# A mixture-of-experts stage of GpSimd gathers and scatters by blocks of 128 rows instead of tiles of 256

### Which function is being tuned?

```python
x = x + _L0_xattn_ref(_layernorm(x), ctx_1024, ...)
# ffn, on _layernorm(x):
gate_logits = einsum('bsd,de->bse', x, gate_w) + gate_b
weights, indices = top_k(gate_logits, 2); weights = softmax(weights)
h = einsum('bsd,edh->ebsh', x, w1) + b1          # d 128, h 2 x 512
xh, gh = split(h, 2); act = silu(gh) * xh
out_e = einsum('ebsf,efd->ebsd', act, w2) + b2
x = x + sum(out_e[chosen two] * weights)
```

### What was edited?

GpSimd goes by blocks of 128 rows. The list is rounded up to blocks of 128 for each expert (at most 39 blocks), while the other engines still go by tiles of 256; the second half of an expert's last tile may then be the first block of the next expert's, which is not counted twice. The gathered blocks lie in a ring of 8, those to be scattered in a ring of 4, each with two semaphores by parity, which 18 small DMAs raise at the start. Nine gathers run ahead of the loop; GpSimd's register loads stand behind the fourth. GpSimd's loop takes a pair of blocks at a time: one list copy and one wait for y, whose count of tiles is worked out in registers from packed words (`where`), then scatter, gather, scatter, gather. The words come from a chain of small GpSimd operations between the counts and the lists. The tiny operations that took the waits are replaced by increments of a semaphore. VectorE works out its ring slots in registers, and writes y and x_now in two instructions each; it moves x of tile t+2 at the end of tile t.

```diff
--- before.py
+++ after.py
@@ -39,8 +39,12 @@
 XT = 256
 MAX_TILES = (CH * TOK - E) // XT + E
 HALVES = XT // P
-AHEAD = 3
-NCOL = HALVES * (MAX_TILES + AHEAD)
+MIN_BLOCKS, MAX_BLOCKS = CH * TOK // P, (CH * TOK - E) // P + E
+XSLOTS, YSLOTS = 8, 4
+AHEAD = XSLOTS + 1
+NCOL = MAX_BLOCKS + 10
+PARTS = TOK // P
+X_BASE, Y_BASE = 64, 80
 HOT_STARTS = (0, NT // 4, NT // 2, NT - NT // 4, NT - NT // 8)
 HOT_PARTS = tuple(zip(HOT_STARTS, HOT_STARTS[1:] + (NT,)))
 QUAD = D // 4
...
@@ -240,11 +252,12 @@
         by_choice = lambda ap: ap.rearrange("p (j t) a c -> p j t a c", j=CH)
         row = sb("row", [P, 6, NCOL])
 
-        lists_all = sb("lists_all", [P, MAX_TILES + 2 * AHEAD, 2, HALVES], I32)
-        taken, taken_a = sb("taken", [1, 2]), sb("taken_a", [1, 1])
-        lists_now = sb("lists_now", [P, 2, 2, HALVES], I32)
-
-        xg, y_sb = spec[:, 0], spec[:, 1]
+        lists_all = sb("lists_all", [P, NCOL + AHEAD, 2], I32)
+        taken_a = sb("taken_a", [1, 1])
+        lists_now = sb("lists_now", [P, 4, 2, 2], I32)
+
+        xg = spec[:].rearrange("p a s r n -> p (a s r) n")
+        y_sb = w1_spare[:, 0, 0:YSLOTS * D].rearrange("p (k d) -> p k d", d=D)
         xT_hi = sb("xT_hi", [P, XT], F32R)
         xT_lo = sb("xT_lo", [P, XT], F32R)
         act, silu = prod1, prod2
...
@@ -291,8 +304,9 @@
         gap_ready, gap_exp, rowsum_ready, counted, bounds_ready, hot_hi_ready, hot_p_ready, hot_c_ready, hots_ready, listed, rows_ready = (
             sem(n) for n in ("gap_ready", "gap_exp", "rowsum_ready", "counted", "bounds_ready", "hot_hi_ready", "hot_p_ready", "hot_c_ready", "hots_ready",
                              "listed", "rows_ready"))
-        gathered = [[sem(f"gathered{par}{h}") for h in range(HALVES)] for par in range(2)]
-        scattered = [[sem(f"scattered{par}{h}") for h in range(HALVES)] for par in range(2)]
+        gathered = [sem(f"gathered{r}") for r in range(2)]
+        scattered = [sem(f"scattered{r}") for r in range(2)]
+        where_ready, passed = sem("where_ready"), sem("passed")
         x_moved, xT_turned, xT_hi_ready, xT_ready, up_done, silu_ready, act_ready, down_done, y_ready = (
             sem(n) for n in ("x_moved", "xT_turned", "xT_hi_ready", "xT_ready", "up_done", "silu_ready", "act_ready", "down_done", "y_ready"))
         lists_taken = sem("lists_taken")
...
@@ -328,11 +342,10 @@
             sp.wait_ge(xn_out, 64)
             load_w1(3)
 
-            sp.wait_ge(bounds_ready, 1)
-            last = sp.value_load(bounds[0:1, E - 1:E], min_val=E, max_val=MAX_TILES)
-            for h in range(HALVES):
-                sp.wait_ge(scattered[0][h], ((last + 1) // 2) * 16 + 16)
-                sp.wait_ge(scattered[1][h], (last // 2) * 16 + 32)
+            sp.wait_ge(where_ready, 1)
+            count = sp.value_load(where[0:1, E + 3:E + 4], min_val=MIN_BLOCKS + 3, max_val=MAX_BLOCKS + 3)
+            for r in range(2):
+                sp.wait_ge(scattered[r], ((count + (4 - r)) // 2) * 16 + (Y_BASE - 48))
             sp.wait_ge(w1_ready, E)
             y_back = y_dram[0:CH * TOK].rearrange("(p t j) d -> p t j d", t=NT, j=CH)
             for c, (first, end) in enumerate(BACK):
...
@@ -704,15 +717,19 @@
             cp(rowsum[:], ranks[:, :, NT - 1]).then_inc(rowsum_ready, 1)
 
             v.wait_ge(counted, 1)
-            op(cp, ex[:, 0, :], bank[:, 3, E:2 * E])
-            op(tt, ex2[:], ex[:, 0, :].unsqueeze(2).to_broadcast([P, E, E]),
-               C("steps").unsqueeze(1).to_broadcast([P, E, E]), ALU.is_gt)
-            op(nc.vector.tensor_reduce, ex[:, 1, :], ex2[:], AX, ALU.add)
-            op(ts, ex[:, 1, :], ex[:, 1, :], 1.0, None, ALU.max)
-            op(nc.vector.tensor_tensor_scan, ex[:, 2, :], C("ones")[:, 0:E], ex[:, 1, :], 0.0, ALU.mult, ALU.add)
-            op(tt, ex[:, 3, :], ex[:, 2, :], ex[:, 1, :], ALU.subtract)
+            op(tt, ex2[:], bank[:, 3, E:2 * E].unsqueeze(2).to_broadcast([P, E, PARTS]),
+               C("steps").unsqueeze(1).to_broadcast([P, E, PARTS]), ALU.is_gt)
+            st.settle()
+            st.done(nc.vector.tensor_reduce(ex[:, 0, :], ex2[:, :, 0::2], AX, ALU.add))
+            st.done(nc.vector.tensor_reduce(ex[:, 1, :], ex2[:], AX, ALU.add))
+            op(ts, ex[:, 0:2, :], ex[:, 0:2, :], 1.0, None, ALU.max)
+            st.settle()
+            for i in range(2):
+                st.done(nc.vector.tensor_tensor_scan(ex[:, 2 + i, :], C("ones")[:, 0:E], ex[:, i, :], 0.0, ALU.mult, ALU.add))
+            st.settle()
             cp(bounds[:], ex[:, 2, :]).then_inc(bounds_ready, 1)
-            op(stt, ex[:, 4, :], ex[:, 3, :], float(XT), bank[:, 3, 0:E], ALU.mult, ALU.add)
+            st.done(tt(ex[:, 4, :], ex[:, 3, :], ex[:, 1, :], ALU.subtract))
+            op(stt, ex[:, 4, :], ex[:, 4, :], float(P), bank[:, 3, 0:E], ALU.mult, ALU.add)
             op(tt, slot_e[:], ranks[:], chosen[:], ALU.subtract)
             op(tt, slot_e[:], slot_e[:], ex[:, 4, :].unsqueeze(2).to_broadcast([P, E, NT]), ALU.add)
             st.settle()
...
@@ -749,42 +765,50 @@
             op(stt, row[:, 4, :], row[:, 0, :], float(-P), row[:, 3, :], ALU.add, ALU.add)
             st.done(stt(row[:, 1, :], bank[:, 7, NCOL:2 * NCOL], 0.0, C("dummy"), ALU.is_equal, ALU.mult))
             st.settle()
-            ts(lists_all[:, 0:MAX_TILES + AHEAD, 0, :], by_tile(row[:, 4, :]), 0.0, None, ALU.max).then_inc(rows_ready, 1)
+            ts(lists_all[:, 0:NCOL, 0], row[:, 4, :], 0.0, None, ALU.max).then_inc(rows_ready, 1)
             op(ts, row[:, 5, :], row[:, 5, :], float(NT), -1.0, ALU.mult, ALU.add)
             op(tt, row[:, 5, :], row[:, 5, :], bank[:, 7, NCOL:2 * NCOL], ALU.add)
             op(stt, row[:, 2, :], row[:, 3, :], (CH * NT - 1.0 / P) / CH, row[:, 5, :], ALU.mult, ALU.add)
             st.settle()
-            stt(lists_all[:, AHEAD:, 1, :], by_tile(row[:, 2, :]), float(CH), by_tile(row[:, 1, :]), ALU.mult, ALU.add).then_inc(rows_ready, 1)
+            stt(lists_all[:, AHEAD:, 1], row[:, 2, :], float(CH), row[:, 1, :], ALU.mult, ALU.add).then_inc(rows_ready, 1)
 
             def keep_xT(n):
 
                 v.wait_ge(xT_hi_ready, n + 1)
                 tt(xT_lo[:], bank[:, 4, 0:XT], xT_hi[:].bitcast(F32), ALU.subtract).then_inc(xT_ready, 1)
 
-            def move_x(n):
-
-
-                cp(x_now[:], xg[:, bass.ds(n % 2, 1)].rearrange("p o h d -> p (o h) d")).then_inc(x_moved, 1)
-
-
-            def end_of(e):
-                return v.value_load(bounds[0:1, e:e + 1], min_val=e + 1, max_val=MAX_TILES)
-
-            v.wait_ge(bounds_ready, 1)
-            ends = [end_of(0), end_of(1)]
+            def move_x(slots):
+
+                for h in range(HALVES):
+                    last = cp(x_now[:, h:h + 1, :], xg[:, bass.ds(slots[h], 1), :])
+                last.then_inc(x_moved, 1)
+
+            def place_of(e):
+
+                w = v.value_load(where[0:1, e:e + 1], min_val=0, max_val=64 ** 3 - 1)
+                return w % 32, (w // 32) % 16, w // 512
+
+            def crossed(e, t, n):
+
+                return sum(((t + (places[f][2] + (n - 1))) // 64 for f in range(e, min(e + n, E))), 0)
+
             v.wait_ge(w1_ready, 2)
             for e in range(2, 4):
                 low_part(e)
-            for h in range(HALVES):
-                v.wait_ge(gathered[0][h], 16)
-            move_x(0)
+            v.wait_ge(where_ready, 1)
+            places = [place_of(0)]
+            for r in range(2):
+                v.wait_ge(gathered[r], X_BASE + 16)
+            move_x([0, 1])
             keep_xT(0)
-            for h in range(HALVES):
-                v.wait_ge(gathered[1][h], 16)
-            move_x(1)
-            ends.append(end_of(2))
+            places += [place_of(1), place_of(2)]
+            for r in range(2):
+                v.wait_ge(gathered[r], X_BASE + 32)
+            one = 2 + (places[0][2] // 64) * (XSLOTS - 1)
+            move_x([one % XSLOTS, (one + 1) % XSLOTS])
             for e in range(E):
-                with v.Fori(ends[e - 1] if e else 0, ends[e]) as t:
+                end, back = places[e][0:2]
+                with v.Fori(places[e - 1][0] if e else 0, end) as t:
 
                     v.wait_ge(down_done, t + 1)
                     for c in range(FC):
@@ -792,22 +816,27 @@
                         stt(act[:, c, :], bank[:, c, 0:XT], b1_col[:, e * 2 * FC + c:e * 2 * FC + c + 1],
                             silu[:, c, :], ALU.add, ALU.mult).then_inc(act_ready, 1)
                     keep_xT(t + 1)
+                    first = 2 * t + back
+                    ahead = first + 4 + crossed(e, t, 2) * (XSLOTS - 1)
                     v.wait_ge(down_done, t + 2)
 
+                    for r in range(2):
+                        v.wait_ge(scattered[r], ((first + (1 - r)) // 2) * 16)
                     for h in range(HALVES):
-                        v.wait_ge(scattered[0][h], (t // 2) * 16 + 16)
-                        v.wait_ge(scattered[1][h], ((t + 1) // 2) * 16 + 16)
```

(183 more changed lines are left out.)

### What does the profiler show before the change?

The page is one execution under the profiler, slowest core; times in us unless marked ns, Lnnn a source line. Parts: engine busy times, 40 slices in busy tenths (PEclk is TensorE's granted clock), DMA queues, the critical chain, the costliest instruction groups (busy, mean ns, idle before and its releaser), DMA issues.

```text
span 241.3 us, 4816 instructions
## 1 busy us (share of the span) xinstructions
PE 191.8 (79%) x1454; PEld 176.6 (73%) x1454; DVE 153.5 (64%) x410; ACT 95.3 (40%) x230; POOL 129.5 (54%) x199
## 2 busy tenths in 40 slices
PE   7999999899999202969999997989887989896000
PEld 5998977799899201759999997979776988795000
DVE  3884696699896889656656753664465544454155
ACT  0373561111150596925435443333333333342052
POOL 0010161524666000376888888788888888878400
PEclk9986979999999755599999999999999999999555
DMA  6999700000000565011121112111211112233195
GB/s 207 282 343 348 220 3 0 0 0 3 0 0 19 175 174 175 11 46 44 44 44 54 44 44 44 44 45 52 48 45 33 54 46 43 50 46 52 49 362 148
DMA packets 14270, 20.74 MB, mean 86 GB/s; under 512 B 2672, under 2 KB 9360, under 8 KB 14224
## 3 DMA queue, kind: packets, MB, share of 16 engines
q1 hardware_dynamic: 9872, 14.06, 18.5%
q0 software_dynamic: 3008, 5.87, 10.3%
q10 hardware_dynamic: 1376, 0.64, 1.1%
HBM read 15.61 MB, written 4.95 MB: 85 GB/s over the span
## 4 chain that ended last, share of the span: by engine, by line
PE 36%; POOL 26%; DVE 13%; issue 12%; DMA 9%; POOLq 1%; ACT 1%; DVEq 1%; SPq 0%
POOL y_rows L902 13%; POOL spec L884 9%; DMA y_rows<-spec,lists_now 7%; PE bank L938 5%; PE bank L990 4%; PE bank L991 4%; PE bank L953 3%; PE bank L975 3%; POOL taken L879 2%; PE bank L1138 2%; PE bank L1010 2%; DMA xq<-y_rows 2%; PE bank L1007 2%; PE bank L1009 1%; DVE shared_a L739 1%
## 5 line engine op out<-in xcount | busy, mean ns | idle before, releaser
L468 ACT ACTIVATE prod<-bank,b_col 128x256 f32<-128x256 f32 x84 | 39.8, 474 | 64.4 <-PE bank L1128 64.4
L1124 PE MATMUL bank<-xT_hi,w_hi 128*128 128x256 f32 x168 | 48.9, 291 | 0.0
L1128 PE MATMUL bank<-xT_lo,w_hi 128*128 128x256 f32 x168 | 47.3, 281 | 0.0
L1125 PE MATMUL bank<-xT_hi,w_lo 128*128 128x256 f32 x168 | 47.1, 280 | 0.0
L902 POOL DMA_INDIRECT y_rows<-spec,lists_now x42 | 41.8, 994 | 9.7 <-issue 9.4
L1138 PE MATMUL bank<-w_sb,prod 128*128 128x128 f32 x336 | 42.3, 279 | 5.5 <-DVE prod L792 5.3
L1138 PEld LDWEIGHTS bank<-w_sb,prod 128*128 128x128 f32 x336 | 39.1, 192 | 8.4 <-DVE prod L792 8.1
L884 POOL DMA_INDIRECT spec<-xn_rows,lists_now x40 | 40.1, 1002 | 9.2 <-issue 7.7
L792 DVE SCALAR_TENSOR_TENSOR prod<-bank,b_col,prod 128x256 f32<-128x256 f32 x84 | 36.1, 478 | 7.1 <-ACT prod L468 4.5
L1124 PEld LDWEIGHTS bank<-xT_hi,w_hi 128*128 128x128 f32 x168 | 31.8, 189 | 0.1
L1125 PEld LDWEIGHTS bank<-xT_hi,w_lo 128*128 128x128 f32 x168 | 31.7, 189 | 0.0
(11 more groups left out here) (177 smaller groups left out, 342.9 us busy)
## 6 DMA issues: line engine op xcount, KB each, us to landing
xq<-in_L_ffn_w SPq DMA_DIRECT2D x2, 1024.0 KB, 4.8
xq<-y_rows SPq DMA_DIRECT2D x2, 640.0 KB, 5.0
xq<-in_x SPq DMA_DIRECT2D x2, 512.0 KB, 6.1
x_sb<-in_L_ffn_w SPq DMA_DIRECT2D x1, 1024.0 KB, 12.1
w_spare<-in_L_ffn_w SPq DMA_DIRECT2D x1, 1024.0 KB, 12.7
xn_rows<-xq SPq DMA_DIRECT2D x4, 256.0 KB, 2.3
xq<-y_rows SPq DMA_DIRECT2D x2, 384.0 KB, 4.7
const<-const_table SPq DMA_DIRECT2D x1, 675.0 KB, 10.2
```

Source lines behind the costliest of these rows:

```text
L468: nc.scalar.activation(silu[:, c, :], bank[:, c, XT:2 * XT], ACT.Silu, bias=b1_col[:, e * 2 * FC + FC + c:e * 2 * FC + FC + c + 1]).then_i ...
L1124: mm(dst, w1_hi[:, e, cols], xT_hi[:], start=True, stop=False)
L1125: mm(dst, w1_lo[:, e, cols], xT_hi[:], start=False, stop=False)
L1128: last = mm(dst, w1_hi[:, e, cols], xT_lo[:], start=False, stop=True)
```

### How long did it take before?

| what | value |
|---|---|
| time, median of 3 runs | 247.68 us (244.23 to 248.74) |
| the profiled execution: time, span | 243.09 us, 241.3 us |
| PE busy | 191.8 us (79%) |
| DVE busy | 153.5 us (64%) |
| POOL busy | 129.5 us (54%) |
| ACT busy | 95.3 us (40%) |

### What was predicted before the run?

The prediction took GpSimd's issuing of indirect DMAs as the bound. With the loop from about 113 us and 18.25 pairs making 101 to 108 us, the last scatter lands near 217 instead of 228; 10 us off gives 238 us, range 231 to 246.

### What happened to the run time?

Slower: a run takes 5.4% more time than it did.

| | before | after |
|---|---|---|
| time, median of 10 runs | 245.95 us (242.20 to 249.03) | 258.21 us (255.20 to 262.86) |
| ratio of the times | | 1.054 (95% interval 1.048 to 1.060) |
| profiled execution: time, span | 243.09 us, 241.3 us | 256.19 us, 254.4 us |
| POOL busy | 129.5 us | 125.2 us |
| scatters | 42 | 36 |

Some executions of every kernel have a lower mean granted TensorE clock (mostly 0.86 to 0.89, not 0.90 to 0.92) and take some 5 us longer, so the ratios compare only the faster ones, which average 256.2 us for the changed kernel.

The account below looks back on a forecast made before the run.

Parts of the forecast that it names:

- GpSimd's issuing of indirect DMAs bounds the loop: From about 122 to 228 us the kernel before is bound by GpSimd issuing indirect DMAs, not by TensorE.
- 36 or 37 blocks in place of 42: Scatters: 4096 rows fill 32 blocks, 8 experts leave some half a block each; 36 or 37, at most 39.
- A pair costs 5.5 to 5.9 us, for most of the register arithmetic hides behind the running issues: GpSimd's loop: about 5.5 to 5.9 us a pair of blocks, with most register arithmetic for waits hidden behind running issues.
- the removal of the two tiny operations: GpSimd's loop: two tiny operations go from each pair, 0.18 us each.
- 18.25 pairs: GpSimd's loop: 18.25 pairs of blocks make 101 to 108 us, against 116 for 21 tiles.
- TensorE's bound of 4.86 us a tile stays: TensorE keeps 21 tiles at 4.86 us: last tile at 208.5 us, 214 with two issues and 2.3 us of landing.
- other side: Seven shifts and sums a pair add 1.2 us on GpSimd or delay VectorE: kernel 250 us; slower had chance 0.13.
- GpSimd's loop starts at about 113 us: Loop start: nine gathers ahead instead of six and the register loads delay GpSimd's loop to about 113 us.
- The rings take up the scatter waits: Expert loop: the rings of 8 and 4 also take up scatter waits, such as 4.19 us at 194.79.
- Priming DMAs and the chain of tiny operations cost nothing: Before the loop: 18 priming DMAs and the new tiny operations fall where GpSimd is idle; nothing counted for them.

### Why was the prediction wrong?

**The main cause.** GpSimd, which issues the gathers and scatters, was the bound of the expert loop and stayed it. The change took six scatters from it but put register arithmetic into each pair of blocks at a place where nothing runs beside it: the count for the wait for y is worked out behind a wait for the list copy. GpSimd stood idle for 1.85 us between list copy and scatter (about 2.6 us once in four pairs), and a pair of blocks took 6.93 us where a tile of two halves had taken 5.54 us. With nothing but the two waits swapped the kernel took 247.7 instead of 256.2 us (1.020 and 1.054 of the time before), and the hole fell to 1.01 us. The same kind of arithmetic put into the kernel before made the loop 23.6 us longer behind the list wait and 0.5 us longer behind the gathers. So undoing the exposure gave back 8.5 of the 13.1 us lost. The other 4.6 us are mostly the later start of the loop, which no run explains in full.

Point by point:

- *GpSimd's issuing of indirect DMAs bounds the loop*: right. With VectorE's copy of x moved off its critical place and GpSimd's waits as in the change, two of four runs took 256.1 and 256.2 us and the others more.
- *36 or 37 blocks in place of 42*: right, 36.
- *A pair costs 5.5 to 5.9 us, for most of the register arithmetic hides behind the running issues*: this is the step that failed. It was 6.93 us, and 7.6 us or more for the first pair of each turn. Four fused register operations of 0.08 to 0.24 us (0.85 us together) ran only after the list copy. Behind them 0.79 us lay between the sequencer's increment and the scatter's start, where the kernel before had 0.15 us behind a tiny operation; the prediction counted the removal of the two tiny operations as a gain. In these kernels the arithmetic hid where issues already handed to GpSimd ran beside it (a scatter and a gather in the changed kernel with the waits swapped, the two gathers in the kernel before), and stood open where the sequencer had just waited for GpSimd's last work to end. (18.25 pairs at 5.5 us are 100 us, not 101; that changes nothing.) The Trainium skill, "Perfetto Trace Analysis", section "Per-engine timelines", says that an instruction which the sequencer handles alone waits for its semaphore in the sequencer, which takes the next only afterwards, while an engine's instruction waits in a queue and sets the sequencer free. The trace agrees: the first register operation starts 0.02 us after the list copy ends.
- *TensorE's bound of 4.86 us a tile stays*: wrong, too. VectorE got two half copies and two half additions for one each, and the arithmetic for their ring slots behind the wait for the down products; from y to the first product 0.96 us became 2.04 us and a tile took 5.42 us. The prediction's sum costed nothing on VectorE; only its other side named a delay there. In the changed kernel this is hidden behind GpSimd; with the two waits swapped it is what held the loop at 112.9 us. With x copied while TensorE does the down products as well, the pace was 4.83 us again and the loop 106.3 us.
- *GpSimd's loop starts at about 113 us*: its list copy came at 114.10 us, a near hit, but its first scatter only at 116.92 us. The nine gathers had 1.94 us of register loads behind the fourth, up to 0.5 us of landing wait between others and 1.15 us of wait for the copy of x ahead of the ninth, and then came the hole of 2.62 us. The first scatter is 4.1 us later than before, of 13.1 us that the span grew; no run took it apart further.
- *The rings take up the scatter waits*: there was little to take up. The 4.19 us at 194.79 us are the time from issue to landing of a scatter, and GpSimd went on meanwhile: its scatters at 193.48 and 199.02 us lie 5.54 us apart, as at other tiles, and VectorE waited only 3.7 us in all for scatters. After the change it waited 25.0 us, but that was the shadow of the slow GpSimd: the changed kernel with a ring of 8 for y stayed at 1.052 of the time before.
- *Priming DMAs and the chain of tiny operations cost nothing*: right, as far as the start of the gathers shows it. The chain ended at 99.07 us, ahead of the lists that the first gather also waits for (VectorE wrote them until 99.49 us), and that gather started at 99.76 us, before at 100.42 us.
- *The other side*, arithmetic that is not hidden and adds 1.2 us a pair, with 250 us: this is what happened, with 256.2 us and not 250. The hole grew by more, from 0.43 us between list copy and first DMA before the change to 1.85 us, 1.4 us a pair. It was given too small a chance although the order of the waits in the code spoke for it.

The scatters together, from the first to the last, in us: before 112.9; changed 121.6; waits swapped 112.9; waits swapped and x copied earlier 106.3. The forecast had 217 - 113 = 104 us in mind, with the last landing in it. So a gain of 6.6 us was there in the loop. What took it is register arithmetic at two places, each behind a wait, and on VectorE the split copies beside it. The forecast time of 238 us was also counted down from a median of three runs, 247.68 us, where ten runs gave 245.95 us.

### What carries over to other kernels?

Where the count of a wait or a slot of a ring is an expression over registers, find where its instructions really stand, in the order of instructions or as the sequencer's rows in the chain of waits; they belong right behind a long instruction that the engine still has to run, and not right behind a wait for the engine's own last work. Cost such arithmetic on each engine that gets it, at about 0.24 us for a fused operation, and count what the sequencer needs to start a DMA after a wait that it took itself. A bound that lies 12% behind the first one (TensorE's 4.86 us a tile behind GpSimd's 5.54 us) has to be costed as well: once the waits were swapped it set the pace, at 5.42 us.

### What did the runs show of the hardware that was not expected?

- A fused register operation takes 0.24 us as the median on GpSimd's sequencer (72 of them, 0.08 to 0.28 us) and 0.28 us for those of x_now's slots on VectorE's (80 of them, 0.07 to 0.31 us), longer than GpSimd's tiny operation on one element (0.18 us).
- An indirect DMA on GpSimd starts 0.15 us after a tiny operation that took the waits, in the kernel before, where the sequencer could run ahead; 0.48 us after it where the sequencer had been held at a wait just before; and 0.79 us after the sequencer's own increment. Between issues in a row lie 0.30 us in the kernel before, in the changed one and in the variants of both.
